# Two layers of a graph network on one core: in the collecting pass ScalarE copies the edge attributes into PSUM, and VectorE multiplies from there

## The chip, the cores and the metric

One core of one Trainium2 chip runs the whole kernel. The metric is the device time of one execution in microseconds (us), the median of several executions.

## The reference, cut to what matters

The graph has 6250 nodes with 128 features each and 100000 edges, sorted by their destination. The first layer is an attention layer; the second is the one that this change touches. For each edge it gathers a row of the node table, multiplies it by the edge's 128 attributes and adds the product into the node at the edge's other end, once in each direction:

```python
def _L1_gnn_ref(r, e, a):
    rij = r[a[:, 0]] * e
    rji = r[a[:, 1]] * e
    out = jax.ops.segment_sum(rij, a[:, 1], num_segments=r.shape[0])
    out = out + jax.ops.segment_sum(rji, a[:, 0], num_segments=r.shape[0])
    return out
x = _layernorm(x + _L0_gnn_ref(x, edge_attr_16, ...), axis=-1)
x = _layernorm(x + _L1_gnn_ref(x, edge_attr_128, edge_index_t), axis=-1)
```

Everything is float32.

## The kernel before, in words

The kernel runs six phases one after another, each a block of programs for the engines: ordering, nodes, attention (us 90 to 1340), a first layer norm, `phase_scatter` (about us 1355 to 2415), `phase_collect` (about us 2420 to 3505) and `phase_norm2` (to the end).

Edges are handled in tiles of 128 (one edge for each partition), tiles in quads of 4, quads in groups of 4, so that a group has 16 tiles and 2048 edges. There are 49 regular groups (`GROUPS`) and 3 groups with 48 repeated tiles (the residual groups): tiles whose edges fall into more than one block of 128 nodes. `ALLG` is 52, so there are 208 quads and 832 tiles.

`phase_scatter` computes for each edge the row of its destination times the edge's attributes and stores the products to HBM in the order of the sources, with one indirect DMA for each tile (L1595). There the multiply (L1671) takes one operand from SBUF (`ea_s`) and one from a PSUM bank.

`phase_collect` does the other direction and adds both up:

- GpSimd issues one indirect DMA for each tile (L1779), 832 in all, which gathers 128 rows of `x1_rows` into `got_rows`, a buffer of two groups. From the third group on it first waits until TensorE is done with the quad that lay in that place (`tot_d`), which is 8 quads back.
- SyncE loads the edge attributes `ea_c` (two groups deep) and the sorted products `srow` (three groups deep), in turn: `load_ea(g)`, then `load_sorted(g + 1)`. A regular group needs 2 DMAs of each kind; a residual group 16 of each (L1745, L1758). `load_ea(g)` waits for `fwd_ready`, that is for the multiplies of group g - 2; `load_sorted(g)` waits for `tot_s`, TensorE's work on group g - 3.
- VectorE, for each quad: waits for the gathers, multiplies `got_rows` by `ea_c` in place, 128x512, both in SBUF (L1847, `fwd_ready`), then adds the previous quad's sums from PSUM into two accumulators (L1837, 8 adds). Once for each group it also makes `nrel` (L1810) and `rel` (L1820), both small, and the one-hot matrices `O` (L1823, 128x2048).
- ScalarE makes the other one-hot matrices `OS` with 4 Abs (L1791) and one Relu (L1795) for each quad, as soon as `nrel` of the group is there and the buffer is free, up to two groups ahead.
- TensorE, for each quad: 4 products of `O` with `got_rows` (side 0, after `fwd_ready`), then 4 of `OS` with `srow` (side 1, after `OS_ready`), into three PSUM banks a side (L1872). Bank 6 holds a constant, bank 7 is unused in this phase.

Of the kernel before, what the change touches and what calls it, by code (L numbers as in the profile page):

```python
# [27 lines left out]
ALU = mybir.AluOpType  # L28
# [43 lines left out]
QUADS, QUAD = 4, 4  # L72
# [1407 lines left out]
def load_group(nc, sp, m, g, k, parts, sem):  # L1480

    for rows, slot in parts:
        flat = len(rows.shape) == 1
        v = group_of(rows, g, spread=flat)
        for half in range(2):
            cs = slice(half * G // 2, (half + 1) * G // 2)
            if flat:
                sp.dma_start(slot[:, cs, :], v[cs, :].unsqueeze(0).to_broadcast([P, G // 2, P])).then_inc(sem, 16)
            else:
                sp.dma_start(slot[:, cs, :], v[:, cs, :]).then_inc(sem, 16)  # L1490
# [9 lines left out]
def tile_rows(a, tile):  # L1500
    if len(a.shape) == 1:
        return a.rearrange("(t p) -> t p", p=P)[bass.ds(tile, 1)]
    return a.rearrange("(t p) f -> t p f", p=P)[bass.ds(tile, 1)].rearrange("a p f -> (a p) f")
# [200 lines left out]
def phase_collect(nc, m):  # L1704
    with ExitStack() as ctx:
        sb = lambda name, shape, dt=F32: ctx.enter_context(nc.sbuf_tensor(name, shape, dt))
        sem = lambda name: ctx.enter_context(nc.semaphore(name))
        ea, got_rows = sb("ea_c", [P, 2, G, FEAT]), sb("got_rows", [P, 2, G, FEAT])
# [1 line left out]
        O, OS = sb("O_c", [P, 2, G, P]), sb("OS_c", [P, 2, G, P])  # L1710
        rel, nrel = sb("rel_c", [P, 2, G]), sb("nrel_c", [P, 2, G])
        ea_in, s_in = [sem(f"ea_in_c{k}") for k in range(2)], [sem(f"s_in_c{k}") for k in range(3)]
        idx_ready, link_sem, O_ready, nrel_ready, OS_ready, fwd_ready = (
            sem(n) for n in ("c_idx", "c_link", "c_O", "c_nrel", "c_OS", "c_fwd"))
        abs_done, ABS0 = m.abs_done, QUADS * ALLG
        tot_d, tot_s, added_d, added_s = (sem(n) for n in ("tot_d", "tot_s", "added_d", "added_s"))
        bank = m.bank
        C = m.const
        got = [[m.got[2 * QUADS + QUADS * k + q] for q in range(QUADS)] for k in range(2)]
        GOT0 = 0  # L1720
        iota_bank = bank[6][:, 0:P]
        iota = C[:, C_IOTA:C_IOTA + P]

        def parts(g):

            return 2 if g < GROUPS else G

        def landed(engine, sems, g):

            n = len(sems)  # L1730
            engine.wait_ge(sems[g % n], sum(16 * parts(h) for h in range(g % n, g + 1, n)))

        with nc.Block() as block:
            @block.sync
            def _(sp):
                def load_ea(edges, g):
                    k = g % 2
                    if g >= 2:
                        sp.wait_ge(fwd_ready, QUADS * (g - 1))
                    if g < GROUPS:  # L1740
                        load_group(nc, sp, m, g, k, [(edges.ea, ea[:, k, :, :])], ea_in[k])
                        return
                    for s in range(0, G, 2):
                        for u, tile in enumerate(tiles_of_step(nc, sp, m.ttab, (g - GROUPS) * G + s)):
                            sp.dma_start(ea[:, k, s + u, :], tile_rows(edges.ea, tile)).then_inc(ea_in[k], 16)  # L1745

                def load_sorted(g):
                    k = g % 3
                    if g >= 3:
                        sp.wait_ge(tot_s, QUADS * (g - 2))  # L1750
                    if g < GROUPS:
                        v = m.S[G * P * g:G * P * (g + 1), :].rearrange("(s p) f -> p s f", p=P)
                        for cs in (slice(0, G // 2), slice(G // 2, G)):
                            sp.dma_start(srow[:, k, cs, :], v[:, cs, :]).then_inc(s_in[k], 16)
                        return
                    for s in range(0, G, 2):
                        for u, tile in enumerate(tiles_of_step(nc, sp, m.ttabS, (g - GROUPS) * G + s)):
                            sp.dma_start(srow[:, k, s + u, :], tile_rows(m.S[0:EDGES, :], tile)).then_inc(s_in[k], 16)  # L1758

                def every(edges):  # L1760
                    load_sorted(0)
                    for g in range(ALLG):
                        load_ea(edges, g)
                        if g + 1 < ALLG:
                            load_sorted(g + 1)

                from_edges(sp, m, every)
# [13 lines left out]
            @block.scalar  # L1781
            def _(act):
                for g in range(ALLG):
                    k = g % 2
                    act.wait_ge(nrel_ready, g + 1)
                    for q in range(QUADS):
                        n = QUADS * g + q
                        if g >= 2:
                            act.wait_ge(tot_s, n - 2 * QUADS + 1)
                        for s in range(QUAD * q, QUAD * (q + 1)):  # L1790
                            last = nc.scalar.activation(OS[:, k, s, :], iota, ACT.Abs, bias=nrel[:, k, s:s + 1])  # L1791
                        last.then_inc(abs_done, 1)
                        act.wait_ge(abs_done, ABS0 + n + 1)
                        here = OS[:, k, QUAD * q:QUAD * (q + 1), :]
                        nc.scalar.activation(here, here, ACT.Relu, bias=1.0, scale=-1.0).then_inc(OS_ready, 1)  # L1795

            @block.vector
            def _(dve):
                v = nc.vector
                v.tensor_copy(iota_bank, iota)  # L1800
                v.tensor_copy(m.acc1[:, :, :], m.x1)
                v.memset(m.acc2[:, :, :], 0.0).then_inc(idx_ready, 1)
                dve.wait_ge(idx_ready, 1)

                def source_lanes(g):

                    if g >= 2:
                        dve.wait_ge(OS_ready, QUADS * (g - 1))
                    landed(dve, s_in, g)
                    v.tensor_tensor(nrel[:, g % 2, :], m.baseS[:, G * g:G * (g + 1)], srow[:, g % 3, :, FEAT], ALU.subtract).then_inc(nrel_ready, 1)  # L1810

                def hot(g):

                    k = g % 2
                    if g >= 2:
                        dve.wait_ge(tot_d, QUADS * (g - 1))
                    if g >= GROUPS:
                        here = m.relR[:, G * (g - GROUPS):G * (g - GROUPS + 1)]
                    else:
                        v.tensor_tensor(rel[:, k, :], m.dstT[:, G * g:G * (g + 1)], m.baseB[:, G * g:G * (g + 1)], ALU.subtract).then_inc(link_sem, 1)  # L1820
                        dve.wait_ge(link_sem, g + 1)
                        here = rel[:, k, :]
                    v.tensor_tensor(O[:, k, :, :], iota_bank.unsqueeze(1).to_broadcast([P, G, P]), here.unsqueeze(2).to_broadcast([P, G, P]), ALU.is_equal).then_inc(O_ready, 1)  # L1823

                def sums(n):

                    g, q = n // QUADS, n % QUADS
                    into = windows(nc, dve, m.wtab, g, q)
                    intoS = windows(nc, dve, m.wtabS, g, q)
                    dve.wait_ge(tot_d, n + 1)  # L1830
                    dve.wait_ge(tot_s, n + 1)
                    for u in range(QUAD):
                        for acc, b, part, done in ((m.acc1, into[u], bank[n % 3], added_d), (m.acc2, intoS[u], bank[3 + n % 3], added_s)):
                            if n or u:
                                dve.wait_ge(done, QUAD * n + u)
                            a = acc[:, bass.ds(b, 1), :].rearrange("p b f -> p (b f)")
                            v.tensor_tensor(a, a, part[:, u * P:(u + 1) * P], ALU.add).then_inc(done, 1)  # L1837

                source_lanes(0)
                hot(0)  # L1840
                for g in range(ALLG):
                    k = g % 2
                    landed(dve, ea_in, g)
                    for q in range(QUADS):
                        dve.wait_ge(got[k][q], GOT0 + 16 * QUAD * (g // 2 + 1))
                        part = got_rows[:, k, QUAD * q:QUAD * (q + 1), :]
                        v.tensor_tensor(part, part, ea[:, k, QUAD * q:QUAD * (q + 1), :], ALU.mult).then_inc(fwd_ready, 1)  # L1847
                        if g or q:
                            sums(QUADS * g + q - 1)
                        if g + 1 < ALLG and q == 1:  # L1850
                            source_lanes(g + 1)
                        if g + 1 < ALLG and q == 2:
                            hot(g + 1)
                sums(QUADS * ALLG - 1)
# [105 lines left out]
```

## Time and profile before

The kernel takes 3541.78 us, the median of 3 runs (3537.19 to 3546.25). The profiled execution took 3542.84 us; its span, from the first to the last instruction, is 3541.1 us.

| engine | busy, us | share of the span |
|---|---|---|
| TensorE matmul | 1878.8 | 53% |
| VectorE | 1958.3 | 55% |
| ScalarE | 1023.4 | 29% |
| GpSimd | 2421.1 | 68% |
| DMA engines, by the 40 slices in the last two passes | | 50 to 70% of their time |

Busy counts the time inside instructions, over the whole span. It doesn't say which engine sets the time of a phase; for that one goes to the phase and looks at what ended each engine's idle time. "Idle before" in the rows below is the time in which an engine did nothing ahead of an instruction, and the name behind the arrow is what ended it; "issue" means that it waited for nothing that the profile shows.

### The profile page before, as it was taken

The numbers are of one execution on the slowest core, as the hardware profiler recorded it, in microseconds if no ns is written. First come the engines' busy times: TensorE is split into PE (matmuls) and PEld (weight loads), VectorE is DVE, ScalarE is ACT, GpSimd is POOL, SyncE is SP. The second block draws the span as 40 slices with busy tenths as digits, with TensorE's granted clock in tenths as the row PEclk, the third lists the DMA queues.
The fourth block names the chain that finished last, engine by engine and source line by source line (L and its number), as shares of the span: only waits on it lengthen the run. The fifth ranks groups of instructions, "written<-read, shape, count | busy, mean of one in ns | idle before, by whom it ended". The sixth has DMA issues, their size and how long they took to land. (4 is left out here: it accounts for less than half of the span.)

```text
span 3541.1 us, 51764 instructions
## 1 busy us (share of the span) xinstructions
PE 1878.8 (53%) x9969; PEld 1721.2 (49%) x9970; DVE 1958.3 (55%) x4937; ACT 1023.4 (29%) x2896; POOL 2421.1 (68%) x2502
## 2 busy tenths in 40 slices
PE   4177777777777824343333343322565555555552
PEld 3166777777776823332232332322555555555552
DVE  3877767777767673222222222224666666666676
ACT  0045445444444630000000000002333333343331
POOL 0777777776767205777777777777777777777772
PEclk7567667776666856556666655666767777777876
DMA  3333333333333118666666565565656656656653
GB/s 88 72 71 71 71 71 69 68 70 66 70 67 68 28 48 210 158 164 162 156 166 160 157 167 157 155 128 156 161 153 163 167 153 165 166 154 165 167 138 85
DMA packets 693439, 436.55 MB, mean 123 GB/s; under 512 B 187156, under 2 KB 651310, under 8 KB 693166
## 3 DMA queue, kind: packets, MB, share of 16 engines
q1 hardware_dynamic: 610578, 258.30, 31.0%
q0 software_dynamic: 79872, 173.96, 18.2%
q8 instruction: 84, 1.38, 0.2%
q10 hardware_dynamic: 2716, 1.37, 0.1%
q14 instruction: 189, 1.55, 0.1%
HBM read 355.41 MB, written 77.99 MB: 122 GB/s over the span
## 5 line engine op out<-in xcount | busy, mean ns | idle before, releaser
L780 POOL DMA_INDIRECT ring<-h_rows,src_idx x784 | 756.1, 964 | 273.5 <-issue 233.4
L1595 POOL DMA_INDIRECT rows_by_src<-cross,idx_s x784 | 759.3, 968 | 265.9 <-issue 231.7
L1779 POOL DMA_INDIRECT got_rows<-x_rows,src_idx x784 | 765.5, 976 | 244.5 <-issue 235.3
L1694 PE MATMUL bank<-acc_odd,OT_s 128*128 x1664 | 375.4, 395 | 677.0 <-issue 581.1
L1694 PEld LDWEIGHTS bank<-acc_odd,OT_s 128*128 128x128 f32 x1664 | 324.6, 278 | 727.9 <-issue 721.6
L1872 PE MATMUL bank<-got_rows,O_c 128*128 128x128 f32 x1664 | 345.9, 373 | 498.6 <-DVE got_rows L1847 475.4
L1872 PEld LDWEIGHTS bank<-got_rows,O_c 128*128 128x128 f32 x1664 | 300.4, 271 | 540.5 <-DVE got_rows L1847 469.0
L1837 DVE TENSOR_TENSOR acc<-acc,bank 128x128 f32 x1664 | 465.0, 288 | 175.2 <-issue 118.7
L1671 DVE TENSOR_TENSOR cross<-ea_s,bank 128x512 f32<-128x512 f32 x208 | 143.1, 688 | 741.8 <-DMA rows_by_src<-cross,idx_s 659.0
L1791 ACT ACTIVATE OS_c<-const,nrel_c 128x128 f32<-128x128 f32 x832 | 263.3, 387 | 711.1 <-DVE nrel_c L1810 711.1
L1216 PE MATMUL bank<-ring,O_b 128*128 128x136 f32 x1664 | 349.5, 369 | 89.4 <-DVE ring L1109 80.9
L1216 PEld LDWEIGHTS bank<-ring,O_b 128*128 128x128 f32 x1664 | 299.1, 259 | 100.9 <-DVE ring L1109 86.2
L1198 PEld LDWEIGHTS bank<-sdst,OT_b 128*128 128x128 f32 x1664 | 282.7, 247 | 100.7 <-issue 95.3
L1198 PE MATMUL bank<-sdst,OT_b 128*128 x1664 | 282.1, 291 | 79.9 <-ACT OT_b L814 77.2
L1872 PE MATMUL bank<-srow,OS_c 128*128 128x128 f32 x1664 | 307.6, 347 | 0.0
L1621 ACT COPY cross<-srcT 128x4 f32 (+1 forms) x196 | 38.0, 197 | 913.8 <-DMA rows_by_src<-cross,idx_s 913.8
L1872 PEld LDWEIGHTS bank<-srow,OS_c 128*128 128x128 f32 x1664 | 291.5, 263 | 0.0
L1125 DVE TENSOR_TENSOR acc<-acc,bank 128x136 f32 x416 | 123.2, 296 | 259.2 <-PE bank L1216 161.7
L802 ACT ACTIVATE O_b<-const,nrel_b 128x128 f32<-128x128 f32 x832 | 265.3, 394 | 3.8 <-PE bank L1216 3.8
L1847 DVE TENSOR_TENSOR got_rows<-got_rows,ea_c 128x512 f32<-128x512 f32 x208 | 143.5, 690 | 167.7 <-DMA got_rows<-x_rows,src_idx 156.4
L814 ACT COPY OT_b<-bank 128x512 f32<-128x512 f32 x208 | 117.9, 586 | 403.9 <-PE bank L1182 403.0
L1182 PE MATMUL bank<-const,O_b 128*128 128x128 f32 x832 | 172.8, 361 | 38.1 <-issue 38.1
(278 smaller groups left out, 2222.6 us busy)
## 6 DMA issues: line engine op xcount, KB each, us to landing
srow<-rows_by_src SPq DMA_DIRECT2D x98, 576.0 KB
dstR<-in_dst SPq DMA_DIRECT2D x98, 512.0 KB, 7.9
ea_s<-in_ea SPq DMA_DIRECT2D x98, 512.0 KB, 11.8
ea_c<-in_ea SPq DMA_DIRECT2D x98, 512.0 KB
ring<-h_rows,src_idx POOLq DMA_INDIRECT x784
rows_by_src<-cross,idx_s POOLq DMA_INDIRECT x784, 4.1
got_rows<-x_rows,src_idx POOLq DMA_INDIRECT x784
ef<-in_ea SPq DMA_DIRECT2D x49, 128.0 KB
```

What stands on the lines that cost most here:

```text
L780: nc.gpsimd.indirect_dma_start(ring[:, x % RING, s, :], None, m.H, bass.IndirectOffsetOnAxis(ap=at, axis=0)).then_inc(rows_in[x % RING], 16)
L802: last = nc.scalar.activation(O[:, g % 2, s, :], iota, ACT.Abs, bias=nrel[:, G * g + s:G * g + s + 1])
L1182: last = nc.tensor.transpose(bank[q % 2][:, u * P:(u + 1) * P], O[:, b.a % 2, QUAD * q + u, :], ident)
L1198: last = nc.tensor.matmul(bank[2][:, s * W:(s + 1) * W], OT[:, q % 2, u, :], m.sdst[:, bass.ds(blocks[u], 1), 0:W].rearrange("p b h -> p ( ...
L1216: nc.tensor.matmul(slot(u), O[:, g % 2, s, :], ring[:, g % RING, s, :], start=True, stop=True).then_inc(agg_psum[u], 1)
L1595: nc.gpsimd.indirect_dma_start(m.S, bass.IndirectOffsetOnAxis(ap=at, axis=0), cross[:, k, s, :], None).then_inc(put[k][q], 16)
L1694: last = nc.tensor.matmul(bank[q][:, u * P:(u + 1) * P], OT[:, k, QUAD * q + u, :], m.x1[:, bass.ds(blocks[u], 1), :].rearrange("p b f -> ...
L1779: nc.gpsimd.indirect_dma_start(got_rows[:, k, s, :], None, m.X1, bass.IndirectOffsetOnAxis(ap=at, axis=0)).then_inc(got[k][q], 16)
L1791: last = nc.scalar.activation(OS[:, k, s, :], iota, ACT.Abs, bias=nrel[:, k, s:s + 1])
L1837: v.tensor_tensor(a, a, part[:, u * P:(u + 1) * P], ALU.add).then_inc(done, 1)
L1847: v.tensor_tensor(part, part, ea[:, k, QUAD * q:QUAD * (q + 1), :], ALU.mult).then_inc(fwd_ready, 1)
L1872: last = nc.tensor.matmul(bank[3 * side + n % 3][:, u * P:(u + 1) * P], one_hot[:, s, :], rows[:, s, 0:FEAT], start=True, stop=True)
```

## The change

ScalarE copies each quad of `ea_c` (128x512) into PSUM bank 7, and VectorE's multiply takes its second operand from that bank instead of from SBUF. There is one such bank, so ScalarE waits for `fwd_ready` of the quad before ahead of each copy, and VectorE waits for a new semaphore `ea_ready` ahead of each multiply in place of its wait for the DMA of `ea_c`. The copy comes ahead of the quad's Abs and Relu in ScalarE's program, and the wait for `nrel` behind it. `load_ea` waits for `ea_ready` in place of `fwd_ready`. One semaphore (`idx_ready`) is merged into another.

```diff
+        ea_bank = bank[7][:, :].rearrange("p (s f) -> p s f", s=QUAD)
...
                 def load_ea(edges, g):
                     k = g % 2
                     if g >= 2:
-                        sp.wait_ge(fwd_ready, QUADS * (g - 1))
+                        sp.wait_ge(ea_ready, QUADS * (g - 1))
...
             def _(act):
                 for g in range(ALLG):
                     k = g % 2
-                    act.wait_ge(nrel_ready, g + 1)
+                    landed(act, ea_in, g)
                     for q in range(QUADS):
                         n = QUADS * g + q
+                        if n:
+                            act.wait_ge(fwd_ready, n)
+                        nc.scalar.copy(ea_bank, ea[:, k, QUAD * q:QUAD * (q + 1), :]).then_inc(ea_ready, 1)
+                        if q == 0:
+                            act.wait_ge(nrel_ready, g + 1)
                         if g >= 2:
                             act.wait_ge(tot_s, n - 2 * QUADS + 1)
...
-                v.memset(m.acc2[:, :, :], 0.0).then_inc(idx_ready, 1)
-                dve.wait_ge(idx_ready, 1)
+                v.memset(m.acc2[:, :, :], 0.0).then_inc(link_sem, 1)
+                dve.wait_ge(link_sem, 1)
...
-                    landed(dve, ea_in, g)
                     for q in range(QUADS):
+                        dve.wait_ge(ea_ready, QUADS * g + q + 1)
                         dve.wait_ge(got[k][q], GOT0 + 16 * QUAD * (g // 2 + 1))
                         part = got_rows[:, k, QUAD * q:QUAD * (q + 1), :]
-                        v.tensor_tensor(part, part, ea[:, k, QUAD * q:QUAD * (q + 1), :], ALU.mult).then_inc(fwd_ready, 1)
+                        v.tensor_tensor(part, part, ea_bank, ALU.mult).then_inc(fwd_ready, 1)
```

## Rows read from the trace of the kernel before

**Rows 1.** Groups of instructions, us 2414 to 3541: busy, mean ns | idle before, releasers.
```profile
L1779 POOL DMA_INDIRECT got_rows<-x_rows,src_idx x784 | 765.5, 976 | 244.5 <-issue 235.3 <-POOLq L1548 5.8 <-PE bank L1872 3.4
...
L1791 ACT ACTIVATE OS_c<-const,nrel_c 128x128 f32<-128x128 f32 x832 | 263.3, 387 | 711.1 <-DVE nrel_c L1810 711.1
L1847 DVE TENSOR_TENSOR got_rows<-got_rows,ea_c 128x512 f32<-128x512 f32 x208 | 143.5, 690 | 167.7 <-DMA got_rows<-x_rows,src_idx 156.4 <-DMA ea_c<-in_ea 11.2 <-issue 0.2
L1795 ACT ACTIVATE OS_c<-OS_c 128x512 f32<-128x512 f32 x208 | 131.0, 630 | 6.6
```

**Rows 2.** Line L1779 alone: duration ns min/median/max, starts; idle before: us, times.
```profile
L1779 POOL DMA_INDIRECT got_rows<-x_rows,src_idx x784: 940/944/3827, 2421.2 to 3424.4; - x196
L1779 POOL DMA_INDIRECT got_rows<-x_rows,srcR x48: 940/944/956, 3425.7 to 3484.4; - x48
...
  issue: 249.9, 820
...
  PE bank L1872: 3.4, 11
```

**Rows 3.** Timeline from us 2421 and 2451: start, length, engine, line [idle before].
```profile
2421.25 3.83 POOL L1779 DMA_INDIRECT got_rows<-x_rows,src_idx  x1 [5.84 <-POOLq L1548]
...
2451.52 0.68 DVE L1847 TENSOR_TENSOR got_rows<-got_rows,ea_c 128x512 f32<-128x512 f32 x1
2451.69 1.32 POOL L1779 DMA_INDIRECT got_rows<-x_rows,src_idx  x1 [0.30 <-issue]
2452.11 2.34 DVE L1837 TENSOR_TENSOR acc<-acc,bank 128x128 f32 x8
...
2453.32 0.94 POOL L1779 DMA_INDIRECT got_rows<-x_rows,src_idx  x1 [0.30 <-issue]
...
2454.37 0.69 DVE L1847 TENSOR_TENSOR got_rows<-got_rows,ea_c 128x512 f32<-128x512 f32 x1
```

**Rows 4.** Timeline of the scattering pass, us 1367 to 1369, VectorE and GpSimd.
```profile
1367.43 0.69 DVE L1671 TENSOR_TENSOR cross<-ea_s,bank 128x512 f32<-128x512 f32 x1 [0.81 <-PE bank L1694]
...
1367.81 0.97 POOL L1595 DMA_INDIRECT rows_by_src<-cross,idx_s  x1 [0.30 <-issue]
```

**Rows 5.** Lines L1595, L1671 and L814 alone: duration ns min/median/max.
```profile
L1595 POOL DMA_INDIRECT rows_by_src<-cross,idx_s x784: 965/969/1002, 1356.3 to 2353.3; - x196
...
L1671 DVE TENSOR_TENSOR cross<-ea_s,bank x208: 686/689/690, 1354.7 to 2391.1; 128x512 f32<-128x512 f32 x104
...
L814 ACT COPY OT_b<-bank x208: 562/586/599, 189.1 to 1250.8; 128x512 f32<-128x512 f32 x104
```

**Rows 6.** TensorE, VectorE, GpSimd and the SyncE queue, us 3389 to 3484.
```profile
3389.81 0.68 DVE L1847 TENSOR_TENSOR got_rows<-got_rows,ea_c 128x512 f32<-128x512 f32 x1
...
3392.03 1.91 PE L1872 MATMUL bank<-srow,OS_c 128*128 128x128 f32 x8
...
3393.02 1.15 POOL L1779 DMA_INDIRECT got_rows<-x_rows,src_idx  x1 [0.30 <-issue]
...
3394.79 14.11 SPq L1758 DMA_DIRECT2D srow<-rows_by_src  x16
3410.08 14.16 SPq L1745 DMA_DIRECT2D ea_c<-in_ea  x16
...
3408.59 0.68 DVE L1847 TENSOR_TENSOR got_rows<-got_rows,ea_c 128x512 f32<-128x512 f32 x1
...
3470.06 13.72 SPq L1745 DMA_DIRECT2D ea_c<-in_ea  x16
```

**Rows 7.** Timeline of the pass's end, us 3484 to 3490.
```profile
3484.37 0.94 POOL L1779 DMA_INDIRECT got_rows<-x_rows,srcR  x1 [0.30 <-issue]
3485.49 0.69 DVE L1847 TENSOR_TENSOR got_rows<-got_rows,ea_c 128x512 f32<-128x512 f32 x1 [5.38 <-DMA ea_c<-in_ea]
...
3486.28 2.05 PE L1872 MATMUL bank<-got_rows,O_c 128*128 128x128 f32 x8 [6.33 <-issue]
...
3489.67 0.68 DVE L1847 TENSOR_TENSOR got_rows<-got_rows,ea_c 128x512 f32<-128x512 f32 x1
```

More of the change, by code:

```diff
@@ L1712, in phase_collect @@
         ea_in, s_in = [sem(f"ea_in_c{k}") for k in range(2)], [sem(f"s_in_c{k}") for k in range(3)]
-        idx_ready, link_sem, O_ready, nrel_ready, OS_ready, fwd_ready = (
-            sem(n) for n in ("c_idx", "c_link", "c_O", "c_nrel", "c_OS", "c_fwd"))
+        link_sem, O_ready, nrel_ready, OS_ready, fwd_ready, ea_ready = (
+            sem(n) for n in ("c_link", "c_O", "c_nrel", "c_OS", "c_fwd", "c_ea"))
         abs_done, ABS0 = m.abs_done, QUADS * ALLG
@@ L1820, in hot @@
                         v.tensor_tensor(rel[:, k, :], m.dstT[:, G * g:G * (g + 1)], m.baseB[:, G * g:G * (g + 1)], ALU.subtract).then_inc(link_sem, 1)
-                        dve.wait_ge(link_sem, g + 1)
+                        dve.wait_ge(link_sem, g + 2)
                         here = rel[:, k, :]
```

## The prediction

> **What bounds the kernel now.** I began with the page's first part and its largest groups. GpSimd is the busiest engine (68%), and its time lies in three near-equal groups of 784 indirect DMAs, one a pass; the change touches only the last, so I read the groups of us 2414 to 3541 next [rows 1]. The reader should look there at the idle columns. GpSimd's idle time in front of L1779 is nearly all "issue": it goes from one gather to the next with a gap of 0.30 us. VectorE's multiply L1847, by contrast, waits 156.4 us for gathers to land. So VectorE has slack and GpSimd has none: the pass runs at the pace at which GpSimd issues gathers. The view of L1779 alone [rows 2] says the same: 820 of the gaps are "issue" (249.9 us, 0.305 each), and the 11 put down to TensorE come to 3.4 us, 0.31 each, the same gap; the wait for `tot_d` never holds GpSimd up. A gather costs 0.944 + 0.305 = 1.25 us, a quad 5.0 us, a group 20.0 us.
>
> The median gather is 944 ns, though, and the mean of the 784 is 976 [rows 1, 2]. The timeline shows where the rest comes from [rows 3]. At us 2451.69 a gather starts while the multiply L1847 (from 2451.52, 0.68 long) is running, and takes 1.32 us: it ends 0.81 us after the multiply's end at 2452.20, as though its own work, all but the first 0.13 us, had begun only there. The gather at 2453.32 starts under the adds L1837, one operand in SBUF and one in PSUM, and takes 0.94. I went through the timeline of the whole pass this way: 85 gathers are longer than 0.96 us (beside the very first), and at the start of each of the 85 an L1847 is running; no gather that started under L1837 or L1823 is longer than 0.96.
>
> **The end of the pass** has a different bound. The last gather is over at 3485.3, but the multiply at 3485.49 waited for `ea_c` [rows 7]. Behind it stands SyncE's queue: from 3394.79 it issues six batches of 16 DMAs back to back (`srow` and `ea_c` in turn for three residual groups), some 14.1 us each and 0.8 between them, until 3483.78 [rows 6]. This train starts once TensorE has finished side 1 of quad 187 (3392.03 + 1.91 = 3393.94; the wait is `tot_s` at 188), 0.85 us later. So the time is: gathers up to quad 187, then SyncE's 89 us, then four quads and the layer norm. A gain made before quad 187 moves the train as a whole; one made behind it counts for nothing.
>
> **The change, part by part.**
>
> *The multiply leaves the second SBUF operand.* The sum of the stretches from the groups: 765.5 us less 784 x 0.944 = 740.1 leaves 25.4; of this the very first gather has 3.83 - 0.944 = 2.9 [rows 3], and it runs beside a large copy ahead of the loop that isn't changed. 22.5 us are left. The last 48 gathers have none (max 956 ns) [rows 2], and of the two behind quad 187 (3393.02 is one) I take 0.2 off: 22.3 us. How much of this goes? The nearest rows are in the scattering pass: the same 128x512 multiply with one operand in SBUF and one in a PSUM bank (L1671), beside the same engine's indirect DMAs. The DMA at 1367.81 starts in the middle of such a multiply and takes 0.97 [rows 4], and of 784 none takes more than 1.002 (median 0.969) [rows 5]. Those are stores and ours are gathers; but the gathers under L1837 are gathers, and unstretched too. I take all 22.3, with 0 and 22.3 as the ends. L1810 and L1820 keep two SBUF operands, but at 0.17 to 0.18 us each, once a group, they can stretch a gather by hardly 0.05.
>
> A rule of the Trainium skill speaks against this (SBUF — State Buffer, Who interferes with whom): it says that a VectorE instruction with two SBUF inputs contends with GpSimd's reads only, and infers that descriptor generation, which needs the write side, isn't held up by a `tensor_tensor`. By it the gain would be nothing. The trace doesn't agree as far as these gathers go: 85 of them are stretched by up to 0.53 us, each beside such an instruction. The same section's other rule, that an instruction with at most one SBUF input outside the two-port modes doesn't contend, is what the 22.3 rest on, and rows 4 bear it out.
>
> *The multiply's own length.* 690 ns before [rows 1], 689 for the form with PSUM [rows 5]: nothing.
>
> *The added copies.* 208 copies of 128x512 on ScalarE. SBUF to PSUM isn't in the trace; PSUM to SBUF took 586 ns (L814) [rows 5], SBUF to SBUF 630 (L1795) [rows 1]. I take 0.61: 127 us more on an engine that is busy 394 of some 1085 us in this pass. Per quad ScalarE then needs at most 0.61 + 4 x 0.387 + 0.63 = 2.8 us of 5.0. Is it on the path? The copy of quad n starts after multiply n - 1, and multiply n has to wait for it: 0.61 plus two handovers of up to 0.1, 0.8 us. On VectorE eight adds of 2.35 us stand between any two multiplies; the shortest distance I see is 2.85 (2451.52 to 2454.37) [rows 3], of which 2.17 lie behind the multiply. The copy fits, also if ScalarE is still at it with the quad before. Cover gone, each would cost 0.8 on VectorE (below).
>
> *OS comes later.* ScalarE used to make it up to two groups ahead; now quad n's is ready at most 0.8 + 1.55 + 0.63 = 3.0 us after the end of multiply n - 1. TensorE asks for it behind multiply n, which ends 2.85 us later at the earliest, and behind side 0 of quad n, which takes 2.05 [rows 7]: no wait, even if side 0 took a tenth of that. So 0. Behind ScalarE's new wait for `fwd_ready` stand just these Abs and Relu; who waits for them is TensorE's side 1, and `source_lanes(g + 1)`, which wants quads a group back.
>
> *SyncE.* `load_ea` is released by a copy, some 4 us before the multiply that released it. In the middle of the pass that hides nothing and costs nothing, as a load has a whole group's time. In the train the second batch (3410.08) waited for multiply 191 (3408.59 + 0.68 = 3409.27), while the first was over at 3408.90: 0.4 us that go [rows 6]. Queued on SyncE behind `load_ea` is `load_sorted`, whose own wait is unchanged.
>
> *The tail.* With `ea_c` of the last group landing last, the copy of quad 204 stands in front of the multiply at 3485.49: +0.8. Its OS is now ready 2.2 us behind the copy; the multiply and side 0 take 0.69 + 0.1 + 2.05 = 2.8 [rows 7]: no wait. The next three copies lie under the adds (the multiplies at 3485.49 and 3489.67 are 4.2 us apart).
>
> **The sum:** -22.3 - 0.4 + 0.8 = -21.9 us. From the profiled execution's 3542.84 (span 3541.1 and 1.7 around it) that gives 3520.9. It lies 1.1 above the median of the runs, 3541.78, from which the sum gives 3519.9. I say 3520.
>
> **The rivals.**
>
> *The stretches stay* (no effect): what holds the gather up is the multiply's work on `got_rows`, whichever memory the other operand is in, or gathers behave otherwise than the stores of rows 4. Against: no gather under L1837 or L1823 is stretched, and these read and write SBUF as well. Time: 3541.8 + 0.8 - 0.4 = 3542.2. Chance 7%.
>
> *Part of the gain is lost*: gathers come closer, their landing, not their issue, then sets quad 187, or VectorE falls behind. For: VectorE already waits for landings, not for issues. Against: those waits are 156.4 us in all [rows 1], seven times what is to be gained, so it isn't VectorE that paces, and GpSimd may run 8 quads ahead. Half the gain: 3531. Chance 7%.
>
> *Slower: the handover through the one bank is exposed.* DVE multiply, ScalarE copy, DVE multiply is a ring through one buffer; if the copy isn't hidden by the adds (ScalarE late with Abs and Relu, or a wait for the copy in front of every multiply), VectorE's chain grows by 0.8 x 208 = 166 us, its slack is 156.4 [rows 1], and VectorE becomes the bound: it is then 10 us over the present time, 3552, and from there each further 0.1 us a quad costs 21 us. It decides from 156.4 / 208 = 0.75 us exposed in each quad; from (156.4 - 22.3) / 208 = 0.64 it begins to eat the gain. Against: 2.17 us of adds behind every multiply. Chance 5%.
>
> *The forecast*: 81%, with a range of its own of 3515 to 3526, since the runs of before spread by 4.5 us around their median. To hold 8 in 10 with doubts on how full the relief is and on when the gathers of quad 187 land, I give 3513 to 3531.
>
> A measurement of this kernel can tell a change from none at about 0.3%, that is 10.6 us. Faster by more: the forecast and most of the half case, 87%. The same: the first rival and the rest, 8%. Slower: 5%.
>
> **What would show it.** L1779's mean at 945 to 950 ns over 784 (the first still 3.8 us), no gather above 0.96 beside the multiply, last gather over about 3463. SyncE's train of six, 89 us long as before, starting near 3372. The new copy at 0.6 us, VectorE's waits for ScalarE near nothing save at the three residual groups, VectorE's wait for gathers down from 156 to some 135. Wrong if gathers are still stretched at multiplies with PSUM, if L1847 waits for ScalarE in most quads, or if the train starts later than its gathers allow.

## The result

The changed kernel takes 3514.44 us (median of 6 runs, 3511.25 to 3525.74), the kernel before in the same comparison 3542.15 (6 runs, 3537.19 to 3547.43). The ratio is 0.993 with a 95% interval of 0.9914 to 0.9946, so it is faster by 19 to 30 us. The forecast was 3520 with a range of 3513 to 3531. Run again later beside another set of runs of before, it took 3520.61 against 3545.16, ratio 0.9929 (0.9912 to 0.9946).

The profiled execution took 3511.25 us with a span of 3509.4, against 3542.84 and 3541.1 before.

The groups of the collecting pass after the change (columns as in [rows 1]):

```profile
L1780 POOL DMA_INDIRECT got_rows<-x_rows,src_idx x784 | 742.7, 947 | 244.4 <-issue 234.0 <-POOLq L1548 5.8 <-PE bank L1878 4.6
...
L1853 DVE TENSOR_TENSOR got_rows<-got_rows,bank 128x512 f32<-128x512 f32 x208 | 142.0, 683 | 126.4 <-DMA got_rows<-x_rows,src_idx 113.0 <-ACT bank L1791 12.8 <-DMA got_rows<-x_rows,srcR 0.5
...
L1791 ACT COPY bank<-ea_c 128x512 f32<-128x512 f32 x208 | 122.6, 589 | 580.8 <-DVE got_rows L1853 506.5 <-DMA ea_c<-in_ea 74.2
```

The reader is to put the first line beside the first of [rows 1]: the 784 gathers are busy for 742.7 us in place of 765.5, and GpSimd's idle time in front of them is the same (244.4, before 244.5). 22.8 us have gone from the gathers' own length, none from waiting. The mean is 947 ns; the very first gather, still 3.83 us, makes up the distance to the median of 944. The copies are the new last line, 589 ns each, and VectorE's waits for them come to 12.8 us in three places.

The timeline of the same kernel from us 2912 (start, length, engine, line [idle before]), to be read against [rows 3]:

```profile
2912.84 0.68 DVE L1853 TENSOR_TENSOR got_rows<-got_rows,bank 128x512 f32<-128x512 f32 x1
2913.18 0.94 POOL L1780 DMA_INDIRECT got_rows<-x_rows,src_idx  x1 [0.30 <-issue]
```

At 2913.18 a gather starts halfway through a multiply and takes 0.94 us. Before, such a gather took up to 1.47. Of the 831 gathers behind the first none is longer than 0.96 us now; before, 85 were. Gathers still start under multiplies; it just costs nothing any more. Take those that start at least 0.05 us behind the start of a multiply and at least 0.20 us ahead of its end: before there are 78, and all 78 are longer than 0.96 us, after there are 71, and none is.

Where the 31.7 us between the two spans are, by the starts of the first gather, of SyncE's train of loads, and of the layer norm (the memset L1466):

| stretch | before, us | after, us | difference |
|---|---|---|---|
| start to first gather (code unchanged) | 2421.25 | 2412.16 | -9.1 |
| first gather to start of the train | 973.54 | 950.96 | -22.6 |
| the train, six batches of loads | 88.99 | 88.28 | -0.7 |
| end of the train to multiply 204 | 1.71 | 2.25 | +0.5 |
| multiply 204 to the layer norm | 19.51 | 19.71 | +0.2 |
| layer norm to the end | 36.06 | 36.04 | 0.0 |

The train after the change (SyncE's queue, the first two of the six batches; the last ends at 3451.40), to [rows 6]:

```profile
3363.12 14.27 SPq L1759 DMA_DIRECT2D srow<-rows_by_src  x16
3378.22 13.65 SPq L1746 DMA_DIRECT2D ea_c<-in_ea  x16
...
```

and the last group of the pass behind it, to [rows 7]:

```profile
3452.44 0.94 POOL L1780 DMA_INDIRECT got_rows<-x_rows,srcR  x1 [0.30 <-issue]
3453.03 0.59 ACT L1791 COPY bank<-ea_c 128x512 f32<-128x512 f32 x1 [11.27 <-DMA ea_c<-in_ea]
...
3453.65 0.69 DVE L1853 TENSOR_TENSOR got_rows<-got_rows,bank 128x512 f32<-128x512 f32 x1 [6.10 <-ACT bank L1791]
```

The copy waits for `ea_c`, the multiply for the copy: 0.62 us between the two starts. From the first gather to the layer norm the pass takes 1061.20 us in place of 1083.75; these -22.55 us are the change's own effect. The other 9.1 us lie in phases that it doesn't touch.

### The profile page after: what moved, and what is told of

Read it like the earlier page. It is cut to its first block and busy times, and to the rows that moved or that the text cites. A ratio compares the mean times of both kernels' runs of the same rounds, so it can differ in the third digit from the quotient of the medians.

```text
span 3509.4 us, 52179 instructions
## 1 busy us (share of the span) xinstructions
PE 1879.5 (54%) x9969; PEld 1721.5 (49%) x9970; DVE 1959.8 (56%) x4937; ACT 1149.2 (33%) x3104; POOL 2396.6 (68%) x2502
## 5 line engine op out<-in xcount | busy, mean ns | idle before, releaser
L1595 POOL DMA_INDIRECT rows_by_src<-cross,idx_s x784 | 759.3, 968 | 266.4 <-issue 229.6
L1780 POOL DMA_INDIRECT got_rows<-x_rows,src_idx x784 | 742.7, 947 | 244.4 <-issue 234.0
L1843 DVE TENSOR_TENSOR acc<-acc,bank 128x128 f32 x1664 | 465.2, 288 | 194.7 <-issue 130.1
L1671 DVE TENSOR_TENSOR cross<-ea_s,bank 128x512 f32<-128x512 f32 x208 | 143.1, 688 | 739.8 <-DMA rows_by_src<-cross,idx_s 650.8
L1878 PE MATMUL bank<-srow,OS_c 128*128 128x128 f32 x1664 | 316.4, 354 | 0.0
L1791 ACT COPY bank<-ea_c 128x512 f32<-128x512 f32 x208 | 122.6, 589 | 580.8 <-DVE got_rows L1853 506.5
L1878 PEld LDWEIGHTS bank<-srow,OS_c 128*128 128x128 f32 x1664 | 301.3, 271 | 0.0
L814 ACT COPY OT_b<-bank 128x512 f32<-128x512 f32 x208 | 118.0, 587 | 387.9 <-PE bank L1182 383.9
L1853 DVE TENSOR_TENSOR got_rows<-got_rows,bank 128x512 f32<-128x512 f32 x208 | 142.0, 683 | 126.4 <-DMA got_rows<-x_rows,src_idx 113.0
```

Of the source, the lines that this page charges most:

```text
L1595: nc.gpsimd.indirect_dma_start(m.S, bass.IndirectOffsetOnAxis(ap=at, axis=0), cross[:, k, s, :], None).then_inc(put[k][q], 16)
L1671: v.tensor_tensor(cross[:, k, QUAD * q:QUAD * (q + 1), 0:FEAT], quad_of(ea[:, k, :, :], q), as_quad(bank[q]), ALU.mult).then_inc(back_read ...
L1780: nc.gpsimd.indirect_dma_start(got_rows[:, k, s, :], None, m.X1, bass.IndirectOffsetOnAxis(ap=at, axis=0)).then_inc(got[k][q], 16)
L1853: v.tensor_tensor(part, part, ea_bank, ALU.mult).then_inc(fwd_ready, 1)
L1878: last = nc.tensor.matmul(bank[3 * side + n % 3][:, u * P:(u + 1) * P], one_hot[:, s, :], rows[:, s, 0:FEAT], start=True, stop=True)
```

## The experiments

The theory ("port theory" in the expectations): a gather of GpSimd that starts while VectorE runs an instruction with two inputs in SBUF is held until that instruction ends. Its rivals: the gain came from the new order of waits; the gather is held by work on its own rows; added work on ScalarE or the ring through the one bank costs something that the gain hides. In the tables and texts below "pass" is the distance from the start of the first gather to that of the last (before 1063.12, after 1040.28), and a stretched gather is one above 0.96 us, without the first. A meeting is a gather that starts at least 0.05 us behind the start of a VectorE instruction and at least 0.20 us ahead of its end. On some of the executions the median gather took 947 ns and not 944, which makes a pass 2.0 to 2.5 us longer by itself.

### The copies made and not used

```diff
-                        v.tensor_tensor(part, part, ea_bank, ALU.mult).then_inc(fwd_ready, 1)
+                        v.tensor_tensor(part, part, ea[:, k, QUAD * q:QUAD * (q + 1), :], ALU.mult).then_inc(fwd_ready, 1)
```

with `load_ea` on `fwd_ready` again.

> As the changed kernel, with all 208 copies into the PSUM bank and all the new waits, but the multiply reads the edge attributes from SBUF as before, and the loads wait for the multiply again. Port theory (a gather that starts while a VectorE instruction with two SBUF inputs runs is held until that ends): some 85 stretched gathers and a mean of 972 to 978 ns over the 784, the pass from first to last gather 1063 us as before, time within 4 us of the kernel before (3542). Rival (the gain came from the new order: the waits, ScalarE's later one-hots, or earlier loads): mean at 947 ns, pass 1040 us, time near 3514 to 3520.

Measured: 3555.45 us (10 runs) against 3548.31 (13 runs), ratio 1.0019 (1.0003 to 1.0036). The pass took 1065.44 us, with 85 stretched gathers that add up to 23.25 us over 0.943 each; all 77 meetings with a multiply were stretched. The group of the gathers and one such place in the timeline of this kernel:

```profile
L1780 POOL DMA_INDIRECT got_rows<-x_rows,src_idx x784 | 767.2, 979 | 244.6 <-issue 235.1 <-POOLq L1548 5.8 <-PE bank L1878 3.7
...
2608.60 0.68 DVE L1853 TENSOR_TENSOR got_rows<-got_rows,ea_c 128x512 f32<-128x512 f32 x1
2608.80 1.31 POOL L1780 DMA_INDIRECT got_rows<-x_rows,src_idx  x1 [0.30 <-issue]
```

With all copies and all new waits but the operand in SBUF, the whole gain is gone, and the stretches are back in the same number. The order of the waits gives nothing; the operand's place is the gain. The time missed what was expected: the medians lie 7.1 us apart, not within 4. The profiled execution took 3538.18 us, the lowest of the ten, and its pass is longer than before by 2.3 us, which its 947 ns gathers make up. So no trace shows where the 7.1 us lie, and they stay open.

### The operand from PSUM in half of the quads

```diff
-                        v.tensor_tensor(part, part, ea_bank, ALU.mult).then_inc(fwd_ready, 1)
+                        v.tensor_tensor(part, part, ea_bank if q % 2 == 0 else ea[:, k, QUAD * q:QUAD * (q + 1), :], ALU.mult).then_inc(fwd_ready, 1)
```

with `load_ea` on `fwd_ready` again.

> The multiply takes its second operand from PSUM in quads 0 and 2 of each group and from SBUF in quads 1 and 3; all copies are made. Port theory: stretched gathers only beside multiplies of quads 1 and 3. Going by the kernel before, where all four kinds meet gathers, about half of the 85 and half of the 22.9 us: the pass takes 1048 to 1056 us from first to last gather. Rival (a pattern in the order of the work): all or nothing, 1040 or 1063.

Measured: 3537.20 us in one run; the pass took 1058.44 us, and 52 gathers were stretched by 16.3 us together. All 52 lie beside multiplies of quads 1 (22) and 3 (30), none beside the quads that read PSUM: in kind as the theory has it. Of the meetings, 48 of 48 were stretched in quads 1 and 3, and none of 61 in quads 0 and 2, in one and the same execution. In number it isn't half, and the pass lies above the 1048 to 1056 us that were expected. Before, quads 1 and 3 met 32 of the 85, and quad 0 alone 37. With some stretches gone, the gathers stand otherwise to the multiplies that are left, and more of these meet one. So how many gathers are held depends on how the two rhythms fall together, and a part of the change doesn't give its part of the gain.

### No copies at all

```diff
-                    landed(act, ea_in, g)
...
-                        if n:
-                            act.wait_ge(fwd_ready, n)
-                        nc.scalar.copy(ea_bank, ea[:, k, QUAD * q:QUAD * (q + 1), :]).then_inc(ea_ready, 1)
...
+                v.memset(bank[7][:, :], 1.0)
```

VectorE waits for the loads of `ea_c` itself again, and `load_ea` for `fwd_ready`. The kernel leaves out the edge attributes of this pass: it multiplies by ones.

> Leaves out the edge attributes of this pass: PSUM bank 7 holds ones, written once, VectorE multiplies by it, and ScalarE makes no copy; the loads of the edge attributes are still made and waited for. If the 208 copies are hidden but for the three in front of a late load: the time is 0.5 to 1 us below the changed kernel's, the pass 1040 us. Rival (the ring through the one bank costs something in every quad): several us below it, and VectorE's waits for gathers rise.

Measured: 3528.00 us (4 runs) against 3548.31, ratio 0.9943 (0.9927 to 0.996); pass 1042.80 us with gathers of 947 ns, none stretched. This isn't below the changed kernel (0.993 and 0.9929 of before), so the 208 copies cost nothing that these runs can show. The one place where the profile shows them is the end: from the end of SyncE's train to multiply 204 it took 1.55 us, with copies 2.25 and (in the later run of the changed kernel) 2.14, so 0.6 to 0.7 us. VectorE's waits for gathers were 128.8 us, with copies 113.0: they rose, as the rival had it, but the time that it forecast with them, several us less, didn't come.

### Four and six copies in place of one

```diff
+                        for r in range(3):
+                            nc.scalar.copy(ea_bank, ea[:, k, QUAD * q:QUAD * (q + 1), :]).then_inc(abs_done, 1)
+                            act.wait_ge(abs_done, ABS0 + 4 * n + r + 1)
```

The second kernel has `range(5)`, and 6 in place of 4. The added copies write the same numbers to the same bank.

> Each copy made four times, one behind another, so that ScalarE needs some 2.7 us in front of each multiply and 4.6 us a quad. If the cover is the 2.17 us of adds behind each multiply plus VectorE's waits for gathers: multiplies wait for ScalarE for up to 0.8 us in the quads that used to follow closest, GpSimd is still not held (mean 947 ns, gaps 0.30), the pass 1040 us, only the tail 2 us longer. Rival (VectorE has no slack to give): the pass grows by 208 x 0.5 = 100 us.

> Each copy made six times. In the run with four copies ScalarE needed 4.24 us a quad (one more copy is 0.62 us), so that with six it needs 5.48 us, over the 4.99 us in which GpSimd issues a quad's gathers. If the slower rival's mechanism is real and decides by ScalarE's load: the whole pass goes at ScalarE's pace, 208 x 5.48 = 1140 us against 1042, GpSimd waits for TensorE, time near 3620 us. Rival (the two groups of buffers and VectorE's waits take it up): the pass within 10 us of 1042.

With four: 3530.78 us in one run, pass 1042.26 us (gathers of 947 ns), none stretched. VectorE waited 24.7 us for ScalarE in place of 12.8, and GpSimd was never held: the 624 added copies were hidden as well, all but those of the last group, where multiply 204 started 4.0 us behind the train's end in place of 2.25. With six: 3624.48 us in one run, pass 1113.09 us. The timeline of that kernel, ScalarE, VectorE and GpSimd:

```profile
3000.64 0.59 ACT L1794 COPY bank<-ea_c 128x512 f32<-128x512 f32 x1
3001.16 1.27 ACT L1800 ACTIVATE OS_c<-const,nrel_c 128x128 f32<-128x128 f32 x4
...
3002.47 0.63 ACT L1804 ACTIVATE OS_c<-OS_c 128x512 f32<-128x512 f32 x1
...
3003.00 3.06 ACT L1792 COPY bank<-ea_c 128x512 f32<-128x512 f32 x5
3005.11 0.94 POOL L1780 DMA_INDIRECT got_rows<-x_rows,src_idx  x1 [1.99 <-PE bank L1881]
3006.10 0.59 ACT L1794 COPY bank<-ea_c 128x512 f32<-128x512 f32 x1
...
3006.72 0.69 DVE L1856 TENSOR_TENSOR got_rows<-got_rows,bank 128x512 f32<-128x512 f32 x1 [1.56 <-ACT bank L1794]
```

ScalarE has no idle time in these rows: one quad takes it 5.46 us (3000.64 to 3006.10), VectorE waits 1.56 us for it, and GpSimd 1.99 us for TensorE. From the first multiply to the last it took 1140.8 us, 5.47 a quad in the middle of the pass, which is the pace that was expected (1140). The pass, as it goes by gathers, is 27 us shorter; that fits GpSimd being allowed up to eight quads ahead. The time was 3624 where I had said near 3620. So copies can be exposed, and ScalarE then sets the pace. The point lies between 4.24 us of ScalarE's work a quad (four copies, hidden) and 5.46 (six); that it is the gathers' 4.99 us is argued, not measured. The changed kernel with one copy stands at some 2.5 us. The slower rival had told it another way, as a ring that makes VectorE the bound; here VectorE waited 238.5 us for ScalarE, and ScalarE had no idle time.

### One more VectorE instruction, with two inputs in SBUF or with one

```diff
+                        v.tensor_tensor(bank[6][:, P:3 * P].rearrange('p (a b) -> p a b', a=2), C[:, 0:2 * P].rearrange('p (a b) -> p a b', a=2), C[:, P:2 * P].unsqueeze(1).to_broadcast([P, 2, P]), ALU.add).then_inc(link_sem, 1)
```

In the second kernel the last input is `iota_bank`, which holds the same numbers in PSUM, in place of `C[:, P:2 * P]`. The instruction stands behind each multiply.

> The changed kernel with one more VectorE instruction behind each multiply, a 128x256 add of two SBUF constants into an unused part of PSUM bank 6, which nothing reads. Port theory: gathers that start while it runs are stretched until it ends, although it touches neither the gathers' rows nor writes SBUF: 40 to 70 of them, by up to 0.3 us each, 5 to 12 us on the pass. Rival (a gather is held by work on the gathered rows, or by writes to SBUF): no gather above 0.96 us.

> As the run with the added 128x256 add of two SBUF constants, but its second input comes from PSUM bank 6. Port theory: no gather above 0.96 us, the pass as in the changed kernel (1040 to 1043 us). Rival (any added work on VectorE of that length delays gathers): as many stretched gathers as in that run.

With two SBUF inputs: 3524.49 us in one run, pass 1046.31 us, 31 stretched gathers, 4.5 us together. With one: 3527.29 us in one run, pass 1040.36 us, none stretched. Of the meetings with the added instruction, 25 of 25 were stretched in the first kernel and none of 26 in the second. Of these two I compare only the passes, as what lies ahead of them differed by 7.6 us in the other direction; the first had the 947 ns gathers, which is part of the 5.95 us between the passes. The first kernel at us 2950:

```profile
2950.64 0.42 DVE L1858 TENSOR_TENSOR bank<-const 128x256 f32<-128x256 f32 x1
...
2950.82 1.05 POOL L1780 DMA_INDIRECT got_rows<-x_rows,src_idx  x1 [0.30 <-issue]
```

and the second at us 3343:

```profile
3343.59 0.42 DVE L1858 TENSOR_TENSOR bank<-const,bank 128x256 f32<-128x256 f32 x1
...
3343.80 0.94 POOL L1780 DMA_INDIRECT got_rows<-x_rows,src_idx  x1 [0.31 <-issue]
```

In the first kernel the added instruction ends at 2951.06, 0.24 us into the gather, and the gather takes 0.11 longer than 0.94: again its own work but for the first 0.13 us. In the second the gather starts at nearly the same point of it, 0.21 us in against 0.18, and takes 0.94. This instruction reads constants and writes PSUM. Neither the gathered rows nor a write to SBUF is needed to hold a gather, only the second SBUF input. The number was too high (31, not 40 to 70; 4.5 us, not 5 to 12): I had let the gathers start anywhere over the instruction. Fewer of them meet it than that gives; why is open.

### The changed kernel again, and the train of loads shared out

> The changed kernel once more, on the chip of this call. Its own pass (first to last gather) and the train of loads behind quad 187 should shorten as before: 1040 to 1043 us against 1063 to 1066. If the 6 us by which the first result went beyond the forecast came from the unchanged phases ahead of the pass (the first gather started 9 us earlier there), the median difference here lies between 18 and 26 us. Rival (the change itself gives more than the stretches): 28 us again.

Measured: 24.5 us less than before by the medians (3520.61 and 3545.16), inside the 18 to 26. Pass 1040.35 us, no gather stretched, 1061.24 us from the first gather to the layer norm, where the first profile had 1061.20. In this execution the first gather started at 2422.10, in the first at 2412.16. Over the eleven profiled executions of this case, all with the same code ahead of the pass, the first gather starts anywhere from 2412.16 to 2427.39.

```diff
-                    for s in range(0, G, 2):
+                    for s in range(0, G, 4):
...
+                            h = g + 1
+                            if GROUPS <= h < ALLG:
+                                if q == 0:
+                                    act.wait_ge(ea_ready, QUADS * g)
+                                s0 = QUAD * q + 2
+                                for u, tile in enumerate(tiles_of_step(nc, act, m.ttab, (h - GROUPS) * G + s0)):
+                                    act.dma_start(ea[:, h % 2, s0 + u, :], tile_rows(edges.ea, tile)).then_inc(ea_in[h % 2], 16)
```

The first two lines are SyncE's: every second pair of loads. The others are ScalarE's, behind the Relu of each quad.

> The changed kernel, but for the three residual groups every second pair of loads of edge attributes is issued by ScalarE a quad at a time instead of by SyncE, so that SyncE's train behind quad 187 has 72 DMAs in place of 96. If that train sets the end of the pass: it takes some 67 us in place of 89, the end then goes by the last gathers, and the time is 6 to 9 us below the changed kernel's. Rival (the four last quads and their gathers set it anyway, or ScalarE's issues hold up its copies): no change or some us more.

Measured: 3510.24 us (4 runs) against 3545.16, ratio 0.9899 (0.9883 to 0.9916), beside 0.9929 of the changed kernel in the same comparison: 10.4 us less by the medians, a little more than the 6 to 9 expected. From the first gather to the layer norm it took 1052.80 us, 8.4 less than the changed kernel. SyncE's train was 67.0 us long (3376.53 to 3443.48). The end of the pass in this kernel:

```profile
3465.41 0.95 POOL L1780 DMA_INDIRECT got_rows<-x_rows,srcR  x1 [0.31 <-issue]
...
3468.05 0.69 DVE L1863 TENSOR_TENSOR got_rows<-got_rows,bank 128x512 f32<-128x512 f32 x1 [1.08 <-DMA got_rows<-x_rows,srcR]
```

The last multiplies now wait for gathers (`srcR`) and not for `ea_c`. The last one starts 2.6 us behind the start of the last gather, where in the changed kernel it started 12.8 us behind (3465.22 against 3452.44). So SyncE's train did set the end of the pass, and this version has the lowest median of the case.

## Why the prediction was right, and what it missed

**What paces the pass**: GpSimd's issue of gathers. Right; the gap stayed at 0.30 us, and the whole gain lies in the gathers' length.

**The multiply's own length**: forecast unchanged from 690 ns; it is 683. Nothing hangs on it.

**The copies**: forecast 0.61 us each, hidden; measured 0.589, and hidden. The cover was larger than I said: four copies in a row were hidden as well, though they take longer than the 2.17 us of adds.

**The early release of `load_ea`**: forecast -0.4 us. The second batch of the train starts 0.83 us behind the first one's end (3377.39 to 3378.22), before 1.18 (3408.90 to 3410.08): -0.35. The other 0.35 us of the train's -0.7 is spread over the batches.

**The copy in front of multiply 204**: forecast +0.8, measured +0.5, and +0.2 in what follows. The handover that the term took at up to 0.1 us was 0.03 (the copy is over at 3453.62, the multiply starts at 3453.65).

**The sum** was -21.9 us, the change's own effect -22.55. The forecast time was nonetheless 5.6 us too high against the median, and this is the step that fell short: I took one profiled execution's start of the pass as the start of every run, and allowed 4.5 us for runs, the spread of the three that were shown. The code ahead of the pass alone moves by 15 us between executions. The groups of the attention pass of the kernel before and of the changed one (same code) show where 7.4 of the 9.1 us of the first comparison lie, 0.9 in the gathers' own length and 6.5 in the idle time in front of them:

```profile
L780 POOL DMA_INDIRECT ring<-h_rows,src_idx x784 | 756.1, 964 | 273.5 <-issue 233.4 <-PE bank L1216 40.1
```

```profile
L780 POOL DMA_INDIRECT ring<-h_rows,src_idx x784 | 755.2, 963 | 267.0 <-issue 235.2 <-PE bank L1216 31.8
```

GpSimd waits there for TensorE 8.3 us less in the second. What makes these waits differ from one execution to the next wasn't tried and stays open, as does whether the medians of 6 runs differ by 27.7 and 24.5 us, where the pass gives 22.6, for that reason alone; the interval of the ratio, 19 to 30 us, holds the 22.6. So the gain was forecast by its mechanism and nearly by its size, but the time lies only 1.4 us inside the range: a start of the pass a little earlier in those runs would have put it outside.

**VectorE's waits for gathers** were to fall from 156 to some 135 us and fell to 113.0 (113.5 with the residual ones). VectorE's idle time went to other waits in their place: 12.8 us for ScalarE's copies and 19.5 more in front of the adds (175.2 to 194.7), while the 11.2 for `ea_c` are gone. VectorE wasn't on the path, so it cost nothing. Without the copies the waits for gathers were 128.8, nearer to the 135; why the adds wait longer wasn't isolated.

## What to carry to other kernels

Where GpSimd's issue of indirect DMAs sets the pace, compare the mean of its instructions with their median, and look at what VectorE runs where one is long: an instruction of 0.69 us with two SBUF inputs cost GpSimd here up to 0.53 us, on an engine that seems to have nothing to do with it. Moving one operand to PSUM by an engine with slack takes this away, as long as that engine's work for one step stays under the pace (4.24 us of 4.99 was hidden, 5.46 was not). And follow the end of the pass by itself: here 8 to 10 us lay in one queue that issued 96 small loads behind everything else.

## What the runs showed of the hardware

- A gather's own 0.94 us has some 0.13 us at its front that can pass under a VectorE instruction with two SBUF inputs; the rest begins when that instruction ends (1.32 us at 2451.69, 1.31 at 2608.80, 1.05 at 2950.82). A gather that is past that point isn't held: in the kernel before 134 multiplies start 0.14 us or more into a gather, none of these gathers is longer than 0.96 us, and no such multiply is longer than 0.693.
- The theory has an exception at its edge. In the kernel before 11 gathers that start up to 0.04 us behind the start of a multiply aren't stretched. Instead the multiply takes 0.72 to 0.76 us, and these are the eleven longest of the 208. So the holding goes both ways, but VectorE loses at most some 0.08 us by it, and GpSimd up to 0.53:

```profile
3429.40 0.76 DVE L1847 TENSOR_TENSOR got_rows<-got_rows,ea_c 128x512 f32<-128x512 f32 x1 [1.05 <-DMA got_rows<-x_rows,src_idx]
3429.44 0.94 POOL L1779 DMA_INDIRECT got_rows<-x_rows,srcR  x1 [0.30 <-issue]
```

- The same shows in the mean: the 208 multiplies took 690 ns with two SBUF inputs and a longest of 762, and 683 with one and a longest of 689.
- A 128x512 float32 copy from SBUF to PSUM on ScalarE took 589 ns, SBUF to SBUF with Relu 630.
- In some executions the median gather took 947 ns and not 944; over 832 of them that is 2.5 us.
